# Squares of half blocks: sums of squares of two token tiles in one stationary block

### What does this kernel compute?

```python
gate = sigmoid(f); v = silu(i) * (1.0 - gate)           # i, f, g: projections of xn = layernorm(x)
_, o = associative_scan(combine, (gate, v), axis=1)     # over tokens
rms = o * rsqrt(mean(o * o, axis=-1, keepdims=True) + EPS)
attn = (rms * gnorm_w * g * sigmoid(g)) @ Wo.T
# ...
basis = silu(xn @ w_gate) * (xn @ w_up)                 # 8 units of 128, mixed for each token by its chosen experts
out = x + attn + mixed @ w_down + shared
```

### What was edited?

`square` issues four activations of 64 partitions by 256 tokens for each half of the channels. The upper partitions of the result hold the tokens 256 to 511, the lower ones the tokens 0 to 255, and four blocks of 256 columns hold the four groups of 64 channels. GpSimd adds the blocks in pairs and then the two sums. `square_sums` multiplies two blocks of 128 columns by a matrix of two columns, one for either half of the partitions, and `mean_square` puts the results back in the order of the tiles.

```diff
-        ones = sb("ones", [P, 1])
+        sides = sb("sides", [P, 2])
...
-        state2 = sb("state2", [P, DC, T])
+        state2 = sb("state2", [P, 2 * DC, T // 2])
...
+        pair0 = state2[:, 0]
+        pair1 = state2[:, 2]
...
+        SQ = 4
...
             for b in range(NB):
-                pool.wait_ge(state2_ready, b * DC + DC)
-                nc.gpsimd.tensor_tensor(sumsq, state2[:, 0], state2[:, 1], ALU.add).then_inc(sumsq_ready, 1)
+                pool.wait_ge(state2_ready, (b * DC + 1) * SQ)
+                nc.gpsimd.tensor_tensor(pair0, state2[:, 0], state2[:, 1], ALU.add).then_inc(pair_ready, 1)
+                pool.wait_ge(state2_ready, (b * DC + DC) * SQ)
+                nc.gpsimd.tensor_tensor(pair1, state2[:, 2], state2[:, 3], ALU.add).then_inc(pair_ready, 1)
+                wait_apart(pool, pair_ready, b * DC + DC)
+                nc.gpsimd.tensor_tensor(sumsq, pair0, pair1, ALU.add).then_inc(sumsq_ready, 1)
...
                 sc.wait_ge(state_ready, b * DC + d + 1)
-                nc.scalar.activation(state2[:, d], state[:, d], ACT.Square).then_inc(state2_ready, 1)
+                for h in range(2):
+                    for r in range(2):
+                        nc.scalar.activation(state2[h * 64:h * 64 + 64, 2 * d + r], state[r * 64:r * 64 + 64, d, tokens(h)],
+                                             ACT.Square).then_inc(state2_ready, 1)
...
-                nc.vector.tensor_scalar(meansq[:], aux[:, 0:NT], 0.25 / H, RMS_EPS, ALU.mult, ALU.add).then_inc(meansq_ready, 1)
+                nc.vector.tensor_scalar(meansq[:].rearrange("p (h t) -> p t h", h=2),
+                                        aux[:, 0:NT].rearrange("p (t h) -> p t h", h=2), 0.25 / H, RMS_EPS, ALU.mult,
+                                        ALU.add).then_inc(meansq_ready, 1)
...
-            nc.vector.memset(ones[:], 1.0).then_inc(consts_ready, 1)
+            nc.vector.memset(sides[:], 0.0).then_inc(sides_ready, 1)
+            dve.wait_ge(sides_ready, 1)
+            nc.vector.memset(sides[0:64, 0:1], 1.0).then_inc(consts_ready, 1)
+            nc.vector.memset(sides[64:P, 1:2], 1.0).then_inc(consts_ready, 1)
...
-                for j in range(NT):
-                    last = nc.tensor.matmul(aux[:, j:j + 1], sumsq[:, j * P:(j + 1) * P], ones[:], start=True, stop=True)
+                for j in range(HT):
+                    last = nc.tensor.matmul(aux[:, 2 * j:2 * j + 2], sumsq[:, j * P:(j + 1) * P], sides[:], start=True,
+                                            stop=True)
...
-                    pe.wait_ge(consts_ready, 4)
+                    pe.wait_ge(consts_ready, 5)
```

More of the change, by code:

```diff
@@ L156, in layer_kernel @@
         consts_ready = sem("consts_ready")
+        sides_ready = sem("sides_ready")
         ident_ready = sem("ident_ready")
@@ L198, in layer_kernel @@
         state2_ready = sem("state2_ready")
+        pair_ready = sem("pair_ready")
         gs_ready = sem("gs_ready")
```

### What did one profiled run look like?

One profiled execution on the slowest core, in us unless ns is written; L12 is line 12 of the kernel. 1 busy time (PEld: TensorE's weight loads), 2 busy tenths in 40 slices (PEclk: granted clock), 3 DMA queues, 4 the chain that ended last, 5 costly groups with the idle time before them and its releaser, 6 DMA issues.

```text
span 210.9 us, 3141 instructions
## 1 busy us (share of the span) xinstructions
PE 204.7 (97%) x1127; PEld 174.7 (83%) x1127; DVE 146.0 (69%) x387; ACT 91.4 (43%) x177; POOL 57.9 (27%) x62
## 2 busy tenths in 40 slices
PE   7999989999999999999999999999999999999994
PEld 7899778788897878888898778888899778888883
DVE  2777779779585937678677756687688563666764
ACT  2579973233249453116129654213417773221120
POOL 1631276660000083490000065192000038020000
PEclk9999999999999999999999999999999999999999
DMA  4999991000000200000001020000001000000001
GB/s 127 375 410 240 169 165 36 3 25 2 25 28 25 78 23 3 0 0 25 28 9 41 0 99 5 0 2 25 27 1 50 2 0 3 0 2 25 3 25 50
DMA packets 7040, 11.36 MB, mean 54 GB/s; under 512 B 1008, under 2 KB 5232, under 8 KB 7024
## 3 DMA queue, kind: packets, MB, share of 16 engines
q0 software_dynamic: 1440, 5.51, 10.9%
q1 hardware_dynamic: 5008, 5.51, 7.6%
q10 hardware_dynamic: 576, 0.14, 0.4%
HBM read 9.05 MB, written 2.10 MB: 53 GB/s over the span
## 4 chain that ended last, share of the span: by engine, by line
PE 72%; ACT 11%; DVE 9%; issue 3%; DMA 3%; SPq 1%; DVEq 0%
PE gate_ps L797 20%; PE up_ps L797 19%; PE proj L726 9%; PE wide L719 9%; DMA rec_st<-rec_w 3%; PE wide L742 3%; ACT L375 2%; DVE mixed L592 2%; PE up_ps L726 2%; PE aux L812 2%; DVE si L537 2%; DVE state L541 2%; ACT si L375 1%; PE wide L734 1%; ACT th L371 1%
## 5 line engine op out<-in xcount | busy, mean ns | idle before, releaser
L405 ACT ACTIVATE act<-gate_ps 128x512 f32<-128x512 f32 x32 | 19.1, 598 | 76.7 <-PE gate_ps L797 76.7
L592 DVE SCALAR_TENSOR_TENSOR mixed<-basis,coef,mixed 128x128 f32<-128x128 f32 x112 | 41.4, 370 | 4.0
L576 DVE TENSOR_TENSOR basis<-act,up_ps 128x512 f32<-128x512 f32 x32 | 22.0, 688 | 26.7 <-ACT act L405 26.7
L319 POOL TENSOR_TENSOR state<-state 128x512 f32<-128x512 f32 x4 | 5.1, 1276 | 86.1 <-ACT state L383 86.1
L797 PE MATMUL gate_ps<-rou_hi,xT_hi 128*128 128x512 f32 x64 | 26.6, 416 | 0.0
L797 PE MATMUL gate_ps<-rou_hi,xT_lo 128*128 128x512 f32 x64 | 25.3, 396 | 0.0
L797 PE MATMUL up_ps<-rou_hi,xT_hi 128*128 128x512 f32 x64 | 25.3, 395 | 0.0
L797 PE MATMUL up_ps<-rou_hi,xT_lo 128*128 128x512 f32 x64 | 25.2, 394 | 0.0
L797 PE MATMUL up_ps<-rou_lo,xT_hi 128*128 128x512 f32 x64 | 25.2, 394 | 0.0
L797 PE MATMUL gate_ps<-rou_lo,xT_hi 128*128 128x512 f32 x64 | 25.1, 392 | 0.0
L719 PE MATMUL wide<-xT_hi,rec_hi 128*128 128x512 f32 (+1 forms) x40 | 15.7, 391 | 0.0
(11 more groups left out here) (185 smaller groups left out, 464.2 us busy)
## 6 DMA issues: line engine op xcount, KB each, us to landing
rou_hi<-routed_w POOLq DMA_DIRECT2D x4, 512.0 KB, 6.4
rou_lo<-routed_w POOLq DMA_DIRECT2D x4, 512.0 KB, 7.0
out<-out_sb SPq DMA_DIRECT2D x16, 128.0 KB, 1.7
x_sb<-x SPq DMA_DIRECT2D x3, 512.0 KB, 3.6
rec_st<-rec_w SPq DMA_DIRECT2D x3, 256.0 KB, 5.6
down_hi<-down_w POOLq DMA_DIRECT2D x1, 640.0 KB, 8.1
down_lo<-down_w POOLq DMA_DIRECT2D x1, 640.0 KB, 6.2
x_sb<-x SPq DMA_DIRECT2D x2, 256.0 KB, 3.9
```

Of the source, the lines that this page charges most:

```text
L319: nc.gpsimd.tensor_tensor(sumsq, state2[:, 0], state2[:, 1], ALU.add).then_inc(sumsq_ready, 1)
L405: nc.scalar.activation(act[u][:], gate_ps[u][:], ACT.Silu).then_inc(act_ready[u], 1)
L576: nc.vector.tensor_tensor(basis[u][:], act[u][:], up_ps[u][:], ALU.mult).then_inc(basis_ready[u], 1)
L592: nc.vector.scalar_tensor_tensor(m[:], basis[u][:, k * P:(k + 1) * P], c, m[:], ALU.mult, ALU.add).then_inc(mix_steps, 1)
```

### How fast was the old version?

| | before |
|---|---|
| time, median of 3 runs | 212.9 us (212.87 to 212.96) |
| profiled execution, its own time | 212.73 us |
| its span | 210.9 us |
| TensorE busy | 204.7 us (97%) |
| TensorE weight loads busy | 174.7 us (83%) |
| VectorE busy | 146.0 us (69%) |
| ScalarE busy | 91.4 us (43%) |
| GpSimd busy | 57.9 us (27%) |
| chain that ended last | PE 72%, ACT 11%, DVE 9%, issue 3%, DMA 3% |
| granted TensorE clock | 9 tenths or more in all slices |

### Faster or slower?

New time over old: 1.0494, so slower.

| | before | after |
|---|---|---|
| time, median of 6 runs | 212.93 us (212.87 to 213.19) | 224.64 us (221.66 to 225.91) |
| ratio | | 1.0494 (95% interval 1.0432 to 1.0557) |
| profiled execution, its own time / span | 212.73 / 210.9 us | 223.03 / 221.2 us |
| ScalarE busy | 91.4 us | 100.6 us |
| GpSimd busy | 57.9 us | 61.4 us |

The kernel became 11.7 us slower, and its time now spreads over 4 us. The spread goes with TensorE's granted clock: the fastest of the six had a mean of 1.000, the slowest 0.977, and the profiled one 0.990. The ratio leaves out two executions (225.08 and 225.91 us) that lie more than 1.5% above the fastest; the median is of all six. The profiled span is 10.3 us longer than the one before.

What follows compares the result with a forecast made beforehand. The prediction took TensorE to bound the kernel and summed 212.9 + 4.7 (squares on ScalarE) - 1.5 (saved passes) + 0.2 (GpSimd's adds slowing VectorE) = 216.3 us, range 214.6 to 217.6.

Steps and rivals of the forecast that it cites:

- TensorE sets the end, and both squares lie on its path: Batches 1 to 3: second-half silu and chosenT copy queue behind ScalarE's squares, slack about 0.1 us; a batch loses 1.6 us.
- A square in four pieces costs 0.8 us more: ScalarE: four half-length squares take about 1.3 us in place of 0.53; +4.7 us over batches 1 to 3.
- In batch 0 the squares are free: Batch 0, ScalarE: the squares stand behind the chosenT copy in its order, so they should cost nothing there.
- such an interference: GpSimd's three half-length adds replace one whole; the first may overlap and slow VectorE's work, up to +0.2 us per batch.
- Four saved passes give 1.5 us, and batch 0 gives nothing: TensorE's sum-of-squares matmuls: four fewer passes save about 0.5 us in three batches, -1.5 us; in batch 0 VectorE is later.
- The strongest way to a faster kernel: ScalarE: if four 64-partition squares cost hardly more than one, only saved TensorE work remains, about 211.2 us; faster given 0.03.

### Why the direction was right and the size was not

The main cause of the loss is that ScalarE takes 1.76 us for a square in four pieces of 64 partitions, where a whole one held the queue for 0.54 us, and that in batches 1 to 3 both squares stand ahead of operations that TensorE waits for. With the pieces alone put into the kernel before, it took 225.36 us. With all of the change kept and only the squares of batches 1 to 3 moved behind the copy of the choices, it took 214.07 us in place of 224.64 us. The forecast was 216.3 us; it had the place of most of the loss right and mis-sized or missed three terms.

- *TensorE sets the end, and both squares lie on its path.* Right. The second silu and the copy of the choices each moved by what the square ahead of them grew, and TensorE waited 0.95 us and 1.41 us for them in all three batches. Moving the squares took these waits away.
- *A square in four pieces costs 0.8 us more.* This is the first step that failed: it costs 1.22 us more. The length of a piece was right (0.43 us forecast, 0.416 us measured). Wrong was the overlap of 0.1 us between one activation and the next, which whole squares show in the trace before and which the forecast gave to each piece as well. Pieces of 64 partitions start 0.02 to 0.03 us after the one before has ended, and the operation behind them does the same. Two pieces of all 128 partitions by 256 tokens took 0.72 us together and kept the overlap, and the kernel took 213.80 us with them. Over two squares and three batches that is 7.3 us, and by the traces the stretches from the transposes of the choices to the coefficient sums grew by 7.5 us, instead of 4.7 us. The Trainium skill, "ScalarE: Activation LUTs", section "What ACT_TABLE_LOAD costs", has back-to-back activations overlap by about 93 ns; the trace agrees for 128 partitions (about 0.1 us) and disagrees for the pieces of 64.
- *In batch 0 the squares are free.* This step failed: batch 0 lost 2.0 us. The squares do stand behind the copy there, but two things follow them. ScalarE's activation of the first routed unit, which before had 1.57 us to spare, came about 0.8 us later, and VectorE's mixing of the experts with it. And GpSimd waits for the squares with its adds, and its four subtractions of low parts follow in its queue. They moved 3 us later, to a stretch in which VectorE mixes experts, and three mixes took 3.88 us in place of 2.04 us, while the first operation of the unit took less (0.58 us in place of 1.20 us), 1.2 us more in all. With one pair of the subtractions cut to 8 columns the mixes took 2.05 us, and TensorE's wait for the mean square fell from 2.56 to 0.7 us; that shows the interference, of which this cut takes away 1.8 us. The share of the late activation is read from the traces and was not tested by itself. The forecast named such an interference, but only from GpSimd's adds, and at up to 0.2 us a batch, of which its sum has 0.2 us once. The Trainium skill, "GPSIMD Engine Reference", section "1. Specifications", says that GpSimd shares its SBUF interfaces with VectorE and contends with operations of two SBUF inputs; the trace agrees, as the mixes with two tensors in SBUF take 1.3 us each (3.88 us for three) beside GpSimd instead of 0.38 us, while VectorE's product with a tensor in PSUM stays at 0.69 us.
- *No term for the clock.* This was missing. The waits let TensorE's granted clock fall to the lower of its two levels behind them in some batches and some executions. One fall in batch 1 cost about 1.6 us, and executions with a mean clock of 1.000, 0.990 and 0.977 took 221.66, 223.03 and 225.91 us. By this the median has about 3 us from it, an estimate (224.64 - 221.66). With TensorE's waits in batches 1 to 3 mostly filled by transposes that nobody reads, the median was 222.27 us and the fastest execution 221.65 us. The Trainium skill, "TensorE: Matmul & The Clock Gate", section "What's actually happening", describes a gate that halves the clock after idleness and opens with activity; the trace agrees in the two levels, 0.50 and 1.00.
- *Four saved passes give 1.5 us, and batch 0 gives nothing.* Right: 1.41 us when measured by themselves.
- *The strongest way to a faster kernel: four pieces cost hardly more than one whole square.* It did not come: they took 1.74 us against 0.63 us.

By terms: -1.4 for the passes, +7.5 for the waits on the path, +2.0 for batch 0, +3.0 for the clock (the estimate above) give 11.1 us of the 11.7 us measured; the rest is not assigned. Forecast were -1.5, +4.7, +0.2 and nothing.

### What carries over to other kernels?

Splitting an operation to save work on another engine is paid in the queue of the engine that issues the pieces: count the pieces at their full length, without the overlap that whole operations show, until a trace of such pieces shows it. If the work isn't needed soon, first move it behind whatever the critical engine waits for; here the order alone was worth 10.6 us. An operation that is off the critical path in one place may still have others queued behind it: look one step further on every engine that waits for it. When a queue is pushed later, look at what the engines behind it will then run beside, and count what a new wait of one to two microseconds ahead of TensorE may do to its clock.

### What did the runs show of the hardware that was not expected?

- Activations of 64 partitions by 256 elements last as long as those of 128 partitions (0.416 and 0.424 us) but don't overlap with the next: four take 1.74 us, whereas two of 128 partitions take 0.72 us. It is the same whether a piece stays on its partitions or moves to the other half. What is lost is the overlap behind a piece: a first piece did start 0.10 us before the activation of 128 partitions ahead of it had ended (77.47 us, against 76.97 + 0.60, in the kernel with moved squares). The pieces of these kernels also alternate between the halves, and pieces that stay on one half were not tried, so which of the two prevents the overlap stays open.
- TensorE's granted clock fell to 0.50 after idle stretches of 0.95 and 1.41 us with 3 us of matmuls between them, but in the profiled execution only in one of three batches with the same waits. In the profile of the kernel with the pieces alone, with waits of 0.94 and 1.38 us, it fell in batches 1 and 3. A wait of 2.5 us in batch 0 was followed by a fall in two profiles (of the kernel with moved squares and of that with the waits of batches 1 to 3 filled) and not in that of the changed kernel.
- A stream of subtractions on GpSimd, 1.27 us each, slowed VectorE's operations of two SBUF inputs on 128 elements from 0.38 to up to 1.3 us each.
